# Transposing the softmax weights in 128-column slices that run across heads

## The edit

P's 616 columns are padded to 640 (the last 24 are zero) and transposed in five slices of 128 columns, whatever head they belong to; three slices go to one PSUM bank and two to the other. A slice touches two or three heads, so V is laid out in `v_rows` to match: row r of slice i holds, for each head that the slice touches, that head's V row if the row is the head's, and zeros otherwise. A product of `weigh_v` then covers all heads of its slice (2 or 3, so 34 or 51 columns in layer 0, 66 or 99 in layer 1), and the five products of a unit accumulate in PSUM. GpSimd's copy of V is gone. In its place SyncE issues 12 small transfers for each batch from `vnext` to one of two `v_rows`, after VectorE has written `vnext`. The zeros and the ones columns are written once a layer.

```diff
+CHUNKS = 5
+PW = CHUNKS * P
+UH = 2 * HG
+PT_BANK = ((0, 1, 2), (3, 4))
+
+
+def heads_of(i):
+
+    return range(i * P // Z, (min((i + 1) * P, UH * Z) - 1) // Z + 1)
+
+
+HEADS_A_CHUNK = max(len(heads_of(i)) for i in range(CHUNKS))
+V_PIECES = sum(len(heads_of(i)) for i in range(CHUNKS))
...
+        v_rows = [sb(f"v_rows{q}", [P, 2 * CHUNKS * HEADS_A_CHUNK * 17]) for q in range(2)]
+        head_rows = sb("head_rows", [P, CHUNKS, HEADS_A_CHUNK])
+
+        def v_view(L, buf):
+
+            n, w = 2 if L == 0 else 1, D // ATT[L]["H"] + 1
+            return v_rows[buf][:, 0:n * CHUNKS * HEADS_A_CHUNK * w].rearrange(
+                "p (c i n e) -> p c i n e", c=n, i=CHUNKS, n=HEADS_A_CHUNK)
...
+            def load_v(L, b, buf):
+
+                sp.wait_ge(v_framed, L + 1)
+                sp.wait_ge(A["v_evac", L], b + 1)
+                wait(sp, A["av_ps", L], ATT[L]["units"] * (b - 1))
+                to = v_view(L, buf)
+                n_half, d = to.shape[1], to.shape[4] - 1
+                src = vnext.rearrange("p (c h e) -> p c h e", c=n_half, e=d)
+                for i in range(CHUNKS):
+                    for n, h in enumerate(heads_of(i)):
+                        z0, z1 = max(0, i * P - h * Z), min(Z, (i + 1) * P - h * Z)
+                        r0 = h * Z + z0 - i * P
+                        sp.dma_start(to[r0:r0 + z1 - z0, :, i, n, 0:d], src[z0:z1, :, h, :]).then_inc(A["v_done", L], 16)
...
+                def step(b, r):
                     load_batch(L, b)
+                    load_v(L, b - 1, 1 - r)
                     load_weights(L, b)
+
+                for b in (1, 2, 3):
+                    step(b, b % 2)
+                with sp.Fori(2, 7) as m:
+                    for r in range(2):
+                        step(m * 2 + r, r)
                 sp.wait_ge(bias_split, L + 1)
                 for b in (14, 15):
-                    load_batch(L, b)
-                    load_weights(L, b)
+                    step(b, b % 2)
+                load_v(L, NB - 1, 1)
...
-                def use_v(b):
-
-                    wait(pool, A["av_ps", L], U * b)
-                    pool.wait_ge(A["v_evac", L], b + 1)
-                    pool.sem_inc(pool_wait_carried, 1)
-                    pool.tensor_copy(vaug, vnext).then_inc(A["v_done", L], 1)
...
-                    act.activation(p_sb[u % 2], p_sb[u % 2], ACT.Exp).then_inc(A["exp_done", L], 1)
+                    act.activation(p_sb[u % 2][:, 0:UH * Z], p_sb[u % 2][:, 0:UH * Z], ACT.Exp).then_inc(A["exp_done", L], 1)
...
-                        act.activation(pt_sb[g].rearrange("p a b -> p (a b)"), ps[0:Z, 4 + g, :], ACT.Copy
...
+                        n_cols = len(PT_BANK[g]) * P
+                        act.activation(pt_sb[g].rearrange("p a b -> p (a b)")[:, 0:n_cols], ps[:, 4 + g, 0:n_cols], ACT.Copy
...
-                        for k in range(HG):
-                            ins = pe.transpose(ps[0:Z, 4 + g, k * P:(k + 1) * P], p_sb[u % 2][:, g, k * Z:(k + 1) * Z], ident[:])
+                        for k, i in enumerate(PT_BANK[g]):
+                            ins = pe.transpose(ps[:, 4 + g, k * P:(k + 1) * P], p_sb[u % 2][:, i * P:(i + 1) * P], ident[:])
...
-                def weigh_v(b, u):
+                def weigh_v(b, u, buf):
                     n = U * b + u
                     j, first = (u // 2, u % 2 == 0) if L == 0 else (u, True)
                     if u == 0:
-                        pe.wait_ge(A["v_done", L], b + 1)
+                        pe.wait_ge(A["v_done", L], 16 * V_PIECES * (b + 1))
                     if first:
                         wait(pe, A["attn_done", L], TPB * b + j)
                     for g in range(2):
                         pe.wait_ge(A["pt_sb", L], 2 * n + g + 1)
-                        for k in range(HG):
-                            h = (u % 2) * 8 + g * HG + k if L == 0 else g * HG + k
-                            ins = pe.matmul(ps[:, 6, h * (d + 1):(h + 1) * (d + 1)], pt_sb[g][:, k, :],
-                                            vaug[:, h * (d + 1):(h + 1) * (d + 1)], start=True, stop=True)
+                        half = u % 2 if L == 0 else 0
+                        for k, i in enumerate(PT_BANK[g]):
+                            h, few = half * UH + heads_of(i)[0], len(heads_of(i))
+                            ins = pe.matmul(ps[:, 6, h * (d + 1):(h + few) * (d + 1)], pt_sb[g][:, k, :],
+                                            v_view(L, buf)[:, half, i, 0:few, :].rearrange("p n e -> p (n e)"),
+                                            start=(i == 0), stop=(i == CHUNKS - 1), skip_group_check=True)
...
-                    wait(dve, A["v_done", L], b)
-                    dve.tensor_tensor(vnext[:, 0:H * (d + 1)].rearrange("p (h e) -> p h e", h=H)[:, :, 0:d],
-                                      ps[0:Z, 7, D:2 * D].rearrange("p (h e) -> p h e", h=H),
-                                      bv[:].rearrange("p (h e) -> p h e", h=H), ALU.add).then_inc(A["v_evac", L], 1)
+                    wait(dve, A["v_done", L], 16 * V_PIECES * b)
+                    dve.tensor_tensor(vnext, ps[0:Z, 7, D:2 * D], bv[:], ALU.add).then_inc(A["v_evac", L], 1)
...
-                dve.memset(vnext, 1.0).then_inc(vaug_ones, 1)
-                dve.wait_ge(vaug_ones, L + 1)
+                for t in p_sb:
+                    dve.memset(t[:, UH * Z:PW], 0.0)
+                if L == 1:
+                    dve.wait_ge(A["av_ps", 0], ATT[0]["units"] * NB)
+                for t in v_rows:
+                    ins = dve.memset(t[:], 0.0)
+                ins.then_inc(v_zeroed, 1)
+                dve.wait_ge(v_zeroed, L + 1)
+                for buf in range(2):
+                    ones = v_view(L, buf)[:, :, :, :, d]
+                    for half in range(ones.shape[1]):
+                        ins = dve.tensor_copy(ones[:, half], head_rows[:])
+                ins.then_inc(v_framed, 1)
```

More of the change, by code:

```diff
@@ L147, in flamingo_kernel @@
         token_f, token_i = sb("token_f", [P, 1]), sb("token_i", [P, RING], I32)
-        SCRATCH = 7184
+        SCRATCH = 6740
         scratch = sb("scratch", [P, SCRATCH])
@@ L165, in carve @@
             return got
-        (xhat, xT, ctxs, cT, qT, kbd, vaug, vnext, p0, p1, pt0, pt1, attn, attnT, xst, mv, veps, rstd, mx, rinv,
+        (xhat, xT, ctxs, cT, qT, kbd, vnext, p0, p1, pt0, pt1, attn, attnT, xst, mv, veps, rstd, mx, rinv,
          r_x, r_st, r_mv, r_veps, r_rstd, lg, is_top, slot_of, tmax, tmax2, slot_f
-         ) = carve([P, TPB, D], [P, NC, S], [Z, D], [P, NC, Z], [P, NC, S], [P, NC, 8 * Z], [Z, 16 * 17], [Z, 16 * 17],
-                   [P, 2, GZ], [P, 2, GZ], [Z, HG, P], [Z, HG, P], [P, D], [P, NC, P],
+         ) = carve([P, TPB, D], [P, NC, S], [Z, D], [P, NC, Z], [P, NC, S], [P, NC, 8 * Z], [Z, D],
+                   [P, PW], [P, PW], [P, 3, P], [P, 3, P], [P, D], [P, NC, P],
                    [P, TPB, 6], [P, TPB, 2], [P, TPB], [P, TPB], [P, 2 * HG], [P, 16],
@@ L227, in flamingo_kernel @@
         y_scattered = [sem(f"y_scattered{r}") for r in range(RING)]
-        bias_zeroed, bias_loaded, bias_split, bias_link, vaug_ones = (
-            sem(n) for n in ("bias_zeroed", "bias_loaded", "bias_split", "bias_link", "vaug_ones"))
+        bias_zeroed, bias_loaded, bias_split, bias_link, v_zeroed, v_framed = (
+            sem(n) for n in ("bias_zeroed", "bias_loaded", "bias_split", "bias_link", "v_zeroed", "v_framed"))
         bq_done, b1_turned = sem("bq_done"), sem("b1_turned")
@@ L359, in _ @@
                 load_weights(L, 0)
-                with sp.Fori(1, 14) as b:
+                def step(b, r):
                     load_batch(L, b)
+                    load_v(L, b - 1, 1 - r)
                     load_weights(L, b)
+                for b in (1, 2, 3):
[3 more added lines that the diff above has]
+                        step(m * 2 + r, r)
                 sp.wait_ge(bias_split, L + 1)
                 for b in (14, 15):
-                    load_batch(L, b)
-                    load_weights(L, b)
+                    step(b, b % 2)
+                load_v(L, NB - 1, 1)
                 experts_io(L)
@@ L388, in _ @@
                 pool.memset(t[:], 0.0)
-            for t in (headmask[0], headmask[1], upper, ones_b):
+            for t in (headmask[0], headmask[1], upper, ones_b, head_rows):
                 pool.memset(t[:], 1.0)
@@ L401, in _ @@
                                         fill=0.0, base=d - 1, channel_multiplier=-1))
+            for i in range(CHUNKS):
+                at = i * P - heads_of(i)[0] * Z
+                link(pool.affine_select(head_rows[:, i, :], head_rows[:, i, :], pattern=[[-Z, HEADS_A_CHUNK]], compare_op=ALU.is_ge,
+                                        fill=0.0, base=at, channel_multiplier=1))
+                link(pool.affine_select(head_rows[:, i, :], head_rows[:, i, :], pattern=[[Z, HEADS_A_CHUNK]], compare_op=ALU.is_ge,
```

(29 more changed lines are left out.)

## The program it belongs to

```python
logits = einsum('bshd,bzhd->bhsz', qry, key)      # 256 x 77 for each head
attn   = softmax(logits - mask, axis=-1)          # P below
out    = einsum('bhsz,bzhd->bshd', attn, val)     # P times V
x      = x + tanh(g) * out                        # layer 0: out @ w_o + b_o
```

## Baseline

| of the profiled execution (its own span 1118.8 us) | value |
|---|---|
| TensorE, VectorE, ScalarE, GpSimd busy | 90%, 57%, 41%, 28% |
| attention of layer 0, experts of layer 0 | about 0 to 410 us, 440 to 735 us |
| attention of layer 1, experts of layer 1 | about 745 to 985 us, 1000 to 1119 us |
| `weigh_v` (L778) | 768 products, each in two passes: 1536 records |
| `turn_p` (L764) | 768 transposes |
| start of the three SyncE issues after a turned context (L267, L310, L313) | 201.86, 202.47, 203.06 us |
| next `turn_x` of layer 0 after the one at 199.87 us (L708) | 223.44 us |
| issue to landing of a row tile loaded from DRAM, 129 KB | 2.1 us (median) |
| chain that ended last, from 840 to 870 us | steps of VectorE, and 22.4% issue |

### Its profile

One profiled execution on the slowest core, in us unless ns is written; L12 is line 12 of the kernel. 1 busy time (PEld: TensorE's weight loads), 2 busy tenths in 40 slices (PEclk: granted clock), 3 DMA queues, 4 the chain that ended last, 5 costly groups with the idle time before them and its releaser, 6 DMA issues.

```text
span 1118.8 us, 24415 instructions
## 1 busy us (share of the span) xinstructions
PE 1007.5 (90%) x6840; PEld 891.8 (80%) x6841; DVE 641.7 (57%) x1874; ACT 461.0 (41%) x1088; POOL 310.0 (28%) x523
## 2 busy tenths in 40 slices
PE   4999999999999964999999999958999999929995
PEld 3788888888888854999999999837888888827774
DVE  2667777777777643333323333136899989745552
ACT  1344444444444412444454444413444434306663
POOL 3111212212221131222222223110133323235774
PEclk9999999999999956999999999979999999758998
DMA  6112211123111004110111101021122221032331
GB/s 189 51 51 77 93 59 59 59 70 102 64 59 50 11 24 113 39 33 30 38 34 38 33 29 32 5 78 34 50 68 68 68 65 59 20 91 80 101 104 37
DMA packets 57099, 66.10 MB, mean 59 GB/s; under 512 B 12894, under 2 KB 50903, under 8 KB 57056
## 3 DMA queue, kind: packets, MB, share of 16 engines
q1 hardware_dynamic: 48176, 46.77, 14.3%
q0 software_dynamic: 6816, 16.86, 4.2%
q10 hardware_dynamic: 2064, 1.98, 0.6%
HBM read 45.69 MB, written 21.72 MB: 60 GB/s over the span
## 4 chain that ended last, share of the span: by engine, by line
PE 71%; DVE 14%; issue 7%; POOL 2%; ACT 2%; DMA 1%; DVEq 1%; ACTq 1%; SPq 0%; POOLq 0%
PE ps L947 16%; PE ps L958 15%; PE ps L778 10%; PE ps L755 7%; PE ps L724 5%; PE ps L764 4%; PE ps L736 2%; DVE scratch L1062 2%; PE ps L797 2%; PE ps L739 2%; DVE scratch L1058 2%; DVE scratch L1034 2%; PE ps L822 2%; PE ps L933 1%; PE ps L810 1%
## 5 line engine op out<-in xcount | busy, mean ns | idle before, releaser
L947 PEld LDWEIGHTS ps<-scratch 128*128 128x128 f32 x1560 | 186.4, 195 | 17.3 <-issue 8.2
L947 PE MATMUL ps<-scratch 128*128 128x128 f32 x1560 | 193.3, 280 | 3.9 <-ACT scratch L663 3.0
L778 PEld LDWEIGHTS ps<-scratch 77*128 77x128 f32 x1536 | 189.0, 197 | 6.0 <-DVE scratch L1076 1.6
L778 PE MATMUL ps<-scratch 77*128 77x17 f32 (+1 forms) x1536 | 185.1, 267 | 1.0 <-DVE scratch L1076 0.5
L958 PE MATMUL ps<-w2sb,scratch 128*128 x780 | 185.0, 384 | 0.5 <-ACT scratch L671 0.5
L958 PEld LDWEIGHTS ps<-w2sb,scratch 128*128 128x128 f32 x780 | 142.2, 190 | 22.6 <-issue 1.8
L671 ACT ACTIVATE scratch<-ps,b1T 128x128 f32<-128x128 f32 x390 | 109.4, 379 | 115.7 <-PE ps L958 115.5
L420 POOL TENSOR_TENSOR scratch<-scratch,eps 128x1 f32<-128x1 f32 (+1 forms) x142 | 26.6, 187 | 415.9 <-DVE scratch L1014 143.2
L755 PE MATMUL ps<-scratch 128*128 128x308 f32 x384 | 124.9, 450 | 8.4 <-DVE scratch L1034 6.0
L552 ACT ACTIVATE scratch<-ps 77x512 f32<-77x512 f32 x192 | 103.5, 589 | 48.8 <-PE ps L764 47.7
L1318 DVE TENSOR_SCALAR scratch<-scratch 128x256 f32<-128x256 f32 x78 | 32.3, 414 | 152.2 <-PE ps L933 139.4
(11 more groups left out here) (141 smaller groups left out, 1301.5 us busy)
## 6 DMA issues: line engine op xcount, KB each, us to landing
scratch<-slot_rows SPq DMA_DIRECT2D x78, 129.0 KB, 2.1
w1sb<-in_L_ffn_w_dram SPq DMA_DIRECT2D x16, 512.0 KB, 4.4
w2sb<-in_L_ffn_w_dram SPq DMA_DIRECT2D x16, 512.0 KB, 5.2
xres<-in_x_dram SPq DMA_DIRECT2D x16, 256.0 KB, 5.0
xres<-x_between_layers SPq DMA_DIRECT2D x16, 256.0 KB, 2.7
scratch<-in_ctx_dram SPq DMA_DIRECT2D x32, 77.0 KB
w1sb<-in_L_ffn_W_dram SPq DMA_DIRECT2D x16, 128.0 KB, 2.1
w2sb<-in_L_ffn_W_dram SPq DMA_DIRECT2D x16, 128.0 KB, 2.1
```

Source lines behind the costliest of these rows:

```text
L778: ins = pe.matmul(ps[:, 6, h * (d + 1):(h + 1) * (d + 1)], pt_sb[g][:, k, :], vaug[:, h * (d + 1):(h + 1) * (d + 1)], start=True, stop=True)
L947: ins = pe.matmul(ps[:, 2 * r + n // 4, (n % 4) * P:(n % 4 + 1) * P], w1_tile[:, k, n * P:(n + 1) * P], f_xT[:, k, :], start=(k == 0), sto ...
```

## A guess before measuring

TensorE was taken to pace layer 0's attention; in layer 1 TensorE and VectorE were both full, the waits running through VectorE. Savings 51 + 5 less costs 9 and 3 gave 44 us, so 1079 us, 80% between 1062 and 1106.

## Measured

The edit cost 10.1% of the run time.

The changed kernel took 1234.89 us (median of 4 runs, 1224.03 to 1240.9) against 1122.91 us (4 runs, 1120.06 to 1125.41): a ratio of 1.1006, 95% interval 1.0968 to 1.1045. Its profiled execution has a span of 1229.2 us, 110.4 us more than the 1118.8 of before.

A forecast was written before the change was run, and what follows sets the result against it.

The forecast's parts named there:

- The cost of an issue: SyncE's twelve issues of V per batch: 0.36 us each, 4.3 to 5.5 us with some gap.
- Landing: Arrival of V's pieces in `v_rows` after SyncE's issues: about 2.1 us more.
- the window of 7.6 us: Layer 0, from the end of `make_v` to the product that wants V, after shortening: 7.6 us; V just fits or is slightly late.
- The 9 us charged for being late in layer 0: Layer 0's attention: V just fits or is a little late, charged at 0.6 us a batch, 9 us.
- The strongest rival: Issues 0.6 us apart, slow landing: V 12 us after `make_v`, TensorE waits 4.5 us a layer-0 batch, about 1140 us; slower 0.06.
- In layer 1 a whole batch lies between, so nothing: Layer 1's attention: V's new transfers cost nothing, since a whole batch lies between.
- The gain: TensorE's shorter transposes and products with V in layer 0: 0.8 us a unit, 3.2 us a batch, 51 us over 16.
- the guess of 5 us: Layer 1's attention: 21 us of TensorE freed, but VectorE keeps all its work, so 5 us gained.
- 3 us for clearing `v_rows`: Start of both layers: clearing and framing `v_rows` costs 2 to 3 us, entered as 3.

## Review

### Why the prediction was wrong

I predicted 1079 us, between 1062 and 1106, and 92% for faster; the kernel took 1234.89 us. **The main cause of the measured outcome:** SyncE needs 10.25 us to issue a batch's twelve pieces of V (9.3 us in layer 1). In layer 0 V therefore comes 11.8 us after VectorE has made it, TensorE waits about 3.5 us a batch (42.9 us in 12 waits) and then runs a good part of it at half its clock, which costs another 3.8 us. In layer 1 the issues hold up the next load of x and so set the pace of the whole batch at 16.8 us, against 14.1 before. With V laid out for only two of sixteen batches of each layer the kernel took 1088.0 us, and with six pieces a batch instead of twelve 1089.86 us, against 1118.89 for the kernel before, timed with them.

- **The cost of an issue was the term that failed first.** The prediction took 0.36 us for each, from a load of expert weights, and 4.3 to 5.5 us for twelve. They took 0.85 each. A load from DRAM was the wrong row to go by: in a run that issued twelve different forms, a copy on the chip of 77 rows took 0.83 us with one run a row and 0.91 with two, a load of 77 rows 0.37. Landing was put at 2.1 us and was about 1.4 (from 229.36 to 230.73 us). V was forecast 6.5 to 7.6 us after `make_v` (4.3 and 2.1 make 6.4) and came after 11.8; TensorE was there 8.4 us after it, so the window of 7.6 us was about right. The 9 us charged for being late in layer 0 were 103.4: attention there took 479.5 us, and 376.1 with V laid out for two batches only. The Trainium skill (Perfetto Trace Analysis, What "DMA-bound" means) lists a sequencer's track solid with transfer slices as a limit of its own, and says that the slices are the making of descriptors and not the moving of data. This trace agrees: the row of twelve issues is solid for 10.25 us, while the 16 DMA engines are busy 8% of the time from 219.1 to 227.3 us.
- **The strongest rival had the mechanism, but not its full price.** It said that V would come 12 us after `make_v`, TensorE would wait 4.5 us a batch, and the kernel would take 1140 us. V came after 11.8 us and the wait was 3.43 us in the batch shown. It left two things out, and together they are more than the wait: the clock, about half of layer 0's 103.4 us, and layer 1, whose attention took 321.9 us, and 280.9 with V laid out for two batches only.
- **The clock.** With full clock TensorE makes ten passes with V in 1.20 us; right after the wait it took 1.90, and in the 13.3 us after a wait (230.7 to 244 us) the granted clock was 0.52, which is almost all at 1.2 GHz, after 1.00 (2.4 GHz) before the wait. With 14 products that nobody reads put ahead of the wait, V came no sooner, but the clock was 0.99 in layer 0, the time of one batch there fell from 28.99 to 25.18 us and that of the kernel from 1234.89 to 1179.27. The Trainium skill (TensorE: Matmul & The Clock Gate, HAM oscillation — how this bites in real kernels) describes a kernel that waits for a transfer in every tile and starts each at half the clock; this trace agrees, batch after batch: the twelve stretches of 29 us from 60 to 408 us show granted clocks of 0.78 to 0.94. The kernel before had no such wait and a clock of 1.00 in that stretch.
- **"In layer 1 a whole batch lies between, so nothing" was wrong.** It asked only who waits for V. SyncE executes in order, so what counts too is what stands behind the issues: the load of x. With the same twelve transfers added to the kernel before, into a tile that nobody reads, attention in layer 1 grew from 291.3 to 328.5 us, and attention in layer 0 stayed at 399.5 us.
- **The gain was there, half the size.** The prediction said 3.2 us a batch in layer 0 and 51 us over its 16 batches. The 128-column slices free more than that, 3.96 us (a unit's transposes and products take 1.91 us instead of 2.90). But with V out of the way a batch fell only from 23.43 to 21.68 us: 2.35 us a batch went into three waits for ScalarE and VectorE, of which TensorE's own length had covered all but 0.20. Attention in layer 0 gained 23 us, not 51. In layer 1 the guess of 5 us was low: it gained 10.4 (291.3 to 280.9). With next to no transfers the kernel came to 1088 us, not the 1070 that the prediction's gains and its 3 us for clearing `v_rows` imply.

For a batch of layer 0 that makes 21.68 us with the slices alone, 3.5 for the wait and 3.8 for the clock, together the 28.99 of the changed kernel. The last two are differences between kernels; the wait is also read directly from the trace, the price of the clock is not. What stays open is why a copy on the chip with 77 or 51 rows takes longer to issue than one with 64 or 128. Issuing half of the pieces from another engine wasn't tried; the Trainium skill (DMA: Bandwidth & Descriptors, Rules for kernel authors) says that spreading transfers over engines gives no bandwidth and saves only issue time, and issue time is what was short here. No run here shows it.

### What to carry to other kernels

Count a transfer twice: for the one that waits for it, and for everything behind it on the queue that issues it. Take the time of an issue from a row of the same kind (same source and destination, same number of rows); where there is none, allow two to three times that of a load (2.2 and 2.7 here for 77 and 51 rows). When a wait of a few microseconds is put into every turn of a loop that keeps TensorE full, add what the clock takes afterwards, which was as much again here; and when TensorE is made faster by a sixth in a loop where VectorE is 72% busy, expect the steps that were hidden behind it to take more than half of that back.

### What the runs showed of the hardware

- In a run of twelve small forms an issue on SyncE took between 0.27 and 0.91 us, with no order by bytes, and the pieces of V took 0.54 to 1.28 us: a copy on the chip of one row of 128 bytes takes 0.56 us, of 77 such rows 0.83, of 128 rows 0.54, and in the changed kernel a load of 512 KB in 128 rows 0.37.
- Twenty products that nobody reads made a kernel 42 us faster, and fourteen 56: a TensorE that was kept busy through a wait of about 3.5 us held the clock of 2.4 GHz (granted clock 1.00 and 0.99 in layer 0), where one that stood idle for it came out at 0.52.
- Kernels scatter differently: the four runs of the changed kernel lie within 16.9 us of each other, those of the kernel with 14 spare products ahead of the wait within 4.1. That the clock is the reason isn't shown: the kernel before with twelve issues added, at a clock of 0.99 in layer 0, scatters by 15.4 us.
